# Vision tower on one core: the last Fourier layer's inverse at another map, the logits in banks of their own, the class tokens of all experts as one job

**Profile.** The page is one execution under the profiler, slowest core; times in us unless marked ns, Lnnn a source line. Parts: engine busy times, 40 slices in busy tenths (PEclk is TensorE's granted clock), DMA queues, the critical chain, the costliest instruction groups (busy, mean ns, idle before and its releaser), DMA issues.

```text
span 1483.5 us, 40347 instructions
## 1 busy us (share of the span) xinstructions
PE 1189.7 (80%) x18183; PEld 685.2 (46%) x18183; DVE 867.6 (58%) x1031; ACT 544.2 (37%) x787; POOL 305.7 (21%) x435
## 2 busy tenths in 40 slices
PE   3569699999959699999995969988899577744677
PEld 3334355555534355555553435545555352224652
DVE  6556276777737366666773736656666451057654
ACT  1135144454525334444442533434344360020150
POOL 5451042021323013210222301320203141100000
PEclk9789599999979799999997979989999888965698
DMA  6359989888318999999941899999996347920001
GB/s 150 80 141 233 235 237 220 202 216 191 100 39 218 226 300 339 322 340 311 292 153 38 223 223 319 362 288 294 294 302 187 100 163 250 398 69 9 2 0 29
DMA packets 162085, 300.22 MB, mean 202 GB/s; under 512 B 29416, under 2 KB 107640, under 8 KB 144692
## 3 DMA queue, kind: packets, MB, share of 16 engines
q1 hardware_dynamic: 146202, 260.73, 59.5%
q0 software_dynamic: 15712, 36.92, 9.6%
HBM read 150.22 MB, written 128.48 MB: 188 GB/s over the span
## 4 chain that ended last, share of the span: by engine, by line
PE 64%; DVE 10%; DMA 8%; ACT 7%; issue 5%; SPq 4%; POOL 1%; DVEq 0%; ACTq 0%; POOLq 0%
PE ps L1482 14%; PE ps L1518 12%; PE ps L1550 7%; PE ps L1538 6%; PE ps L1443 4%; PE ps L1412 4%; PE ps L1423 3%; PE ps L1507 3%; PE ps L1498 2%; DMA maps<-arena 2%; PE ps L1612 2%; ACT arena L1299 2%; SPq L1023 2%; DMA arena<-half_inverse 1%; DMA arena<-in_mode_w 1%
## 5 line engine op out<-in xcount | busy, mean ns | idle before, releaser
L1518 PEld LDWEIGHTS ps<-arena 48*128 48x128 f32 x3072 | 193.9, 199 | 127.6 <-issue 89.5
L1518 PE MATMUL ps<-arena 48*128 48x128 f32 x3072 | 214.2, 291 | 46.6 <-DMA arena<-half_inverse 35.6
L978 POOL DMA_DIRECT2D arena<-arena x210 | 121.3, 586 | 547.8 <-ACT arena L1316 546.8
L1299 ACT ACTIVATE arena<-ps,arena 128x1024 f32<-128x1024 f32 x96 | 112.4, 1202 | 252.6 <-PE ps L1518 223.7
L1308 ACT ACTIVATE ps<-ps 128x1024 f32<-128x1024 f32 x144 | 145.5, 1011 | 111.8 <-PE ps L1482 111.6
L1897 DVE STREAM_TRANSPOSE arena<-ps 128x1024 f32<-128x1024 f32 x96 | 177.3, 1932 | 0.6 <-PE ps L1538 0.5
L1482 PE MATMUL ps<-arena 32*32 32x512 f32 x2944 | 157.6, 623 | 5.9 <-issue 4.8
L1887 DVE STREAM_TRANSPOSE arena<-arena 128x2048 f32<-128x2048 f32 x64 | 144.2, 2291 | 25.0 <-issue 14.8
L1538 PE MATMUL ps<-arena 32*32 32x512 f32 x3072 | 151.1, 602 | 5.3 <-DVE arena L1887 3.4
L1550 PE MATMUL ps<-arena 128*64 128x96 f32 x2304 | 126.9, 262 | 32.5 <-DVE arena L1897 29.2
L1550 PEld LDWEIGHTS ps<-arena 128*64 128x64 f32 x2304 | 107.1, 145 | 89.9 <-issue 50.7
(11 more groups left out here) (306 smaller groups left out, 1374.5 us busy)
## 6 DMA issues: line engine op xcount, KB each, us to landing
half_inverse<-arena SPq DMA_DIRECT2D x144, 256.0 KB, 4.1
arena<-half_inverse SPq DMA_DIRECT2D x96, 384.0 KB, 9.9
maps<-arena SPq DMA_DIRECT2D x112, 256.0 KB, 4.1
maps<-inputs SPq DMA_DIRECT2D x112, 256.0 KB, 7.8
arena<-maps SPq DMA_DIRECT2D x28, 1024.0 KB, 12.4
maps<-arena SPq DMA_DIRECT2D x28, 1024.0 KB, 6.8
inputs<-maps SPq DMA_DIRECT2D x28, 1024.0 KB, 9.9
arena<-in_mode_w POOLq DMA_DIRECT2D x48, 384.0 KB, 6.4
```

Source lines behind the costliest of these rows:

```text
L978: eng.dma_start(dst, src).then_inc(modes_st[batch % 2] if part else last_st, 16)
L1299: nc.scalar.activation(half(h_out(l, q), h)[:, 1024 * pair:1024 * pair + 1024], ps[:, 2 * pair:2 * pair + 2, :].rearrange("p b n -> p (b n ...
L1518: last = nc.tensor.matmul(ps[:, b, at:at + 128], gtile[s][rows, 4 * b + 2 * h + n, :], iy[rows, :], start=False, stop=(i >= 2 and n == 1))
```

**Timings so far.**

| what | value |
|---|---|
| median of 3 runs | 1484.42 us (1478.5 to 1487.86) |
| the profiled execution itself | 1485.27 us |
| its span | 1483.5 us |
| TensorE busy | 1189.7 us (80%) |
| VectorE busy | 867.6 us (58%) |
| ScalarE busy | 544.2 us (37%) |
| GpSimd busy | 305.7 us (21%) |
| DMA, 1245 to 1262 us | 333 GB/s, busy share 0.97 |
| DMA, 1262 to 1290 us | 406 to 422 GB/s, busy share 1.00 to 1.02 |
| TensorE clock granted, 1317 to 1347 / 1347 to 1386 / 1386 to 1409 / 1409 to 1436 us | 0.55 / 0.56 / 0.77 / 0.88 |
| issue to landing, `projected_modes` to `kx_last` | 7.2 us (median of 4) |
| issue to landing, `projected_half` to `g_last` | 8.9 us (median of 8) |

**Task.**

```python
def tower(x, cls_tok, ...):                    # 64 images of 64 x 64
    v = concat([x, grid_x, grid_y]) @ p_w + p_b            # 32 channels
    for i in range(4):
        v = fourier_layer(v, W1[i], W2[i]) + v @ w_w[i] + w_b[i]     # 24 x 12 modes kept
        v = batch_norm(v) * bn_g[i] + bn_b[i]
        if i < 3: v = relu(v)
    h = v @ q_w + q_b                                      # [64, 64, 64]
    h = concat([cls_tok, h], axis=1)                       # [64, 65, 64]
    n1 = layernorm(h)
    k, v = head_norm_k(n1), head_norm_v(n1)                # 8 heads of 8
    h = h + n1 + n1 @ (k.T @ v / 65)                       # per head
    n2 = layernorm(h)
    probs = softmax(n2 @ router_w.T)                       # 8 experts, best 2, renormalised
    moe = n2
    for e in range(8):
        moe = moe + combine[:, e] * (gelu(n2 @ w1[e] + b1[e]) @ w2[e] + b2[e])
    return h + moe
```

**Patch.** It has four parts. In the last layer, the x transform of the projected modes moves from behind the seventh streamed map to behind the fourth, and the first half's inverse from behind the thirteenth to behind the tenth; the loads of `g_last` are issued by GpSimd and ScalarE, four each; ScalarE takes its fourth root ahead of the second half's evictions; GpSimd clears `cls_pad` instead of VectorE. In the second norm, the copy of the first token group to `n2r` and the subtraction that follows it stand ahead of the class tokens' steps on ScalarE and VectorE. The logits get PSUM banks 6 and 7 and are computed by group. In the experts' first layer, a pair of experts has two jobs instead of three, and the class tokens of all four pairs are one job at the end.

```diff
@@ jobs
-        (J_N1C, ..., J_N2T, J_N2T2, J_N2C, J_LOG,
-         J_UP) = range(14)
-        J_CT = J_UP + 12
+        (J_N1C, ..., J_N2T, J_N2T2, J_N2C,
+         J_UP) = range(13)
+        J_CT = J_UP + EXPERTS + 1
+        LOGITS = 6
@@ scalar_tokens
-            last_root(2, 32, 1)
             for k, (at, n) in zip((J_N2T, J_N2T2, J_N2C), PARTS):
                 evac(k, n2r[:, at:at + n], 128, n).then_inc(n2_high, 1)
-            wait_evacuated(act, J_LOG)
+                if k == J_N2T:
+                    last_root(2, 32, 1)
+            act.wait_ge(log_shifted, 1)
             nc.scalar.activation(g2, g1, ACT.Exp).then_inc(exp_out, 1)
 
             def gelu(p):
-                for i, (at, n) in enumerate(PARTS):
-                    k = J_UP + 3 * p + i
+                for i, (at, n) in enumerate(PARTS[0:2]):
+                    k = J_UP + 2 * p + i
...
+            def gelu_cls():
+                at, n = PARTS[2]
+                k = J_UP + EXPERTS
+                wait_full(act, k)
+                for p in range(EXPERTS // 2):
+                    last = nc.scalar.activation(hid[p][:, at:at + n], ps[:, bank(k), n * p:n * p + n], ACT.Gelu,
+                                                bias=b1[:, p:p + 1])
+                last.then_inc(job_ev[k % 2], 1)
@@ tensor_tokens
+            def logits(tiles):
+                for t in tiles:
+                    last = nc.tensor.matmul(ps[:, LOGITS:LOGITS + 2, :].rearrange("p b n -> p (b n)")
+                                            [:, 16 * t:16 * t + 16], n2r[:, 128 * t:128 * t + 128], router_r,
+                                            start=True, stop=True)
+                return last
             for i, (k, tiles) in enumerate(zip((J_N2T, J_N2T2, J_N2C), groups)):
+                if i == 2:
+                    wait_evacuated(pe, J_N2T)
+                    pe.wait_ge(parted, 4)
+                    logits(groups[0])
                 pe.wait_ge(n2_ready, i + 1)
                 begin(k)
...
+            wait_evacuated(pe, J_N2T2)
+            logits(groups[1])
             wait_evacuated(pe, J_N2C)
-            wait_evacuated(pe, J_N2T2)
-            pe.wait_ge(parted, 4)
-            begin(J_LOG)
-            for t in range(SLOTS):
-                ...
+            logits(groups[2]).then_inc(log_full, 1)
             def up(p):
-                for i, (at, n) in enumerate(PARTS):
-                    k = J_UP + 3 * p + i
+                for i, (at, n) in enumerate(PARTS[0:2]):
+                    k = J_UP + 2 * p + i
                     begin(k)
+                    if k == J_UP + 1:
+                        pe.wait_ge(log_read, 1)
...
+            def up_cls():
+                at, n = PARTS[2]
+                k = J_UP + EXPERTS
+                begin(k)
+                for p in range(EXPERTS // 2):
+                    for j, part in enumerate((w1h, w1l)):
+                        last = nc.tensor.matmul(ps[:, bank(k), n * p:n * p + n], part[:, 128 * p:128 * p + 128],
+                                                n2r[:, at:at + n], start=(j == 0), stop=(j == 1))
+                last.then_inc(job_full[k % 2], 1)
             for p in range(EXPERTS // 2):
                 up(p)
+            up_cls()
@@ vector_chain
             dve.wait_ge(fin_full, QUADS)
-            nc.vector.memset(cls_pad, 0.0).then_inc(pad_zero, 1)
...
+            def rest(i):
+                k, (at, n) = (J_N2T, J_N2T2, J_N2C)[i], PARTS[i]
+                dve.wait_ge(n2_high, i + 1)
+                src = ps[64:128, bank(k):bank(k) + 4, :].rearrange("p b n -> p (b n)")[:, 0:n]
+                nc.vector.tensor_tensor(n2r[64:128, at:at + n], src, n2r[64:128, at:at + n].bitcast(fp32),
+                                        ALU.subtract).then_inc(job_ev[k % 2], 1)
             last_norm(1, 16, 16)
+            rest(0)
             link(nc.vector.tensor_copy(h1[:, MAPS:COLS], hsum[:, MAPS:COLS]))
             wait_full(dve, J_CLS)
...
             last_norm(2, 32, 1)
-            for i, (k, (at, n)) in enumerate(zip((J_N2T, J_N2T2, J_N2C), PARTS)):
-                ...
             link(nc.vector.memset(comb3, 0.0))
-            wait_full(dve, J_LOG)
+            rest(1)
+            rest(2)
+            dve.wait_ge(log_full, 1)
...
             link(nc.vector.reduce_sum(e3(logits), both.rearrange("p (s i e) -> p s e i", i=2, e=EXPERTS), AX.X))
+            dve.sem_inc(log_read, 1)
@@ last layer
-        EARLY = 12
+        EARLY = 9
+        def last_tile(eng, t):
+            for r in range(4):
+                eng.dma_start(g_last[64 * t + r:64 * t + 4 * KY:4], line_d[:, t, r]).then_inc(gl_in[t], 16)
@@ gpsimd
-            for t in range(2):
-                for r in range(4):
-                    pool.dma_start(g_last[64 * t + r:64 * t + 4 * KY:4], line_d[:, t, r]).then_inc(gl_in, 16)
+            last_tile(pool, 0)
             pool.wait_ge(bank_ev, 8)
             store_lines(pool, 0)
             pool.wait_ge(line_st[0], 32)
             group_load(pool, 0)
+            pool.wait_ge(fin_full, QUADS)
+            nc.gpsimd.memset(cls_pad, 0.0).then_inc(pad_zero, 1)
@@ scalar
+            act.wait_ge(xl_st, 32)
+            last_tile(act, 1)
             act.wait_ge(q_read, 2)
-            act.wait_ge(xl_st, 32)
...
-            for i in range(3):
+            for i in range(4):
                 first_root(act, i)
             act.wait_ge(line_st[0], 32)
...
-            first_root(act, 3)
             scalar_tokens(act)
@@ tensor
-                if k == 6:
+                if k == 3:
                     pe.wait_ge(kl_in, 64)
...
                 if k == EARLY:
-                    pe.wait_ge(gl_in, 16 * 8)
+                    for t in range(2):
+                        pe.wait_ge(gl_in[t], 64)
                     last_inverse(0)
```

More of the change, by code:

```diff
@@ L280, in tower_kernel @@
         xl_real = sem("xl_real")
-        kl_in, xl_full, xl_ev, xl_st, gl_in = sem("kl_in"), sem("xl_full"), sem("xl_ev"), sem("xl_st"), sem("gl_in")
+        kl_in, xl_full, xl_ev, xl_st, gl_in = sem("kl_in"), sem("xl_full"), sem("xl_ev"), sem("xl_st"), sems("gl_in")
         stream_in, fin_full = sems("stream_in", 7), sem("fin_full")
@@ L339, in tower_kernel @@
         exp_out = sem("exp_out")
+        log_full, log_read, log_shifted = sem("log_full"), sem("log_read"), sem("log_shifted")
         spread_full, spread_ev = sem("spread_full"), sem("spread_ev")
@@ L343, in tower_kernel @@
         stored = sem("stored")
-        (J_N1C, J_KVC, J_N1T, J_KV, J_ATT, J_N1T2, J_KV2, J_ATT2, J_CLS, J_N2T, J_N2T2, J_N2C, J_LOG,
-         J_UP) = range(14)
-        J_CT = J_UP + 12
+        (J_N1C, J_KVC, J_N1T, J_KV, J_ATT, J_N1T2, J_KV2, J_ATT2, J_CLS, J_N2T, J_N2T2, J_N2C,
+         J_UP) = range(13)
+        J_CT = J_UP + EXPERTS + 1
         J_OUT = J_CT + 3
@@ L455, in gelu @@
                         .then_inc(job_ev[k % 2], 1)
+            def gelu_cls():
[6 more added lines that the diff above has]
+                last.then_inc(job_ev[k % 2], 1)
             for p in range(EXPERTS // 2):
                 gelu(p)
+            gelu_cls()
             evac(J_CT + 1, combt[:, 512:1024], 128, 512).then_inc(job_ev[(J_CT + 1) % 2], 1)
@@ L537, in tensor_tokens @@
                 last.then_inc(job_full[k % 2], 1)
+            wait_evacuated(pe, J_N2T2)
+            logits(groups[1])
             wait_evacuated(pe, J_N2C)
-            wait_evacuated(pe, J_N2T2)
-            pe.wait_ge(parted, 4)
-            begin(J_LOG)
-            for t in range(SLOTS):
-                last = nc.tensor.matmul(cols(J_LOG, slice(0, 128), 2048)[:, 16 * t:16 * t + 16],
-                                        n2r[:, 128 * t:128 * t + 128], router_r, start=True, stop=True)
-            last.then_inc(job_full[J_LOG % 2], 1)
+            logits(groups[2]).then_inc(log_full, 1)
             def up(p):
-                for i, (at, n) in enumerate(PARTS):
-                    k = J_UP + 3 * p + i
+                for i, (at, n) in enumerate(PARTS[0:2]):
+                    k = J_UP + 2 * p + i
                     begin(k)
+                    if k == J_UP + 1:
+                        pe.wait_ge(log_read, 1)
                     for j, part in enumerate((w1h, w1l)):
@@ L751, in vector_chain @@
             fall = falling.unsqueeze(1).broadcast_to([128, SLOTS, EXPERTS])
-            both = ps[:, bank(J_LOG):bank(J_LOG) + 2, :].rearrange("p b n -> p (b n)")[:, 0:2 * SLOTS * EXPERTS]
+            both = ps[:, LOGITS:LOGITS + 2, :].rearrange("p b n -> p (b n)")[:, 0:2 * SLOTS * EXPERTS]
             logits = h0[:, 0:264]
             link(nc.vector.reduce_sum(e3(logits), both.rearrange("p (s i e) -> p s e i", i=2, e=EXPERTS), AX.X))
+            dve.sem_inc(log_read, 1)
             link(nc.vector.reduce_max(s1, e3(logits), AX.X))
-            nc.vector.tensor_tensor(e3(g1), e3(logits), wide(s1), ALU.subtract).then_inc(job_ev[J_LOG % 2], 1)
-            wait_evacuated(dve, J_LOG)
```

(2 more changed lines are left out.)

**Forecast.** After about 1242 us, where alone the change acts, the kernel was taken as a single chain rather than a full engine. Gains of 10.5 + 4 + 1 + 7.5 = 23 us gave 1461 us, range 1450 to 1472.

**Effect.** Run time went down by 1.5%.

| what | before | after |
|---|---|---|
| median of 4 runs | 1483.86 us (1478.5 to 1487.86) | 1457.96 us (1453.53 to 1470.96) |
| ratio of the times | | 0.9848, 95% interval 0.9801 to 0.9896 |
| span of the profiled execution | 1483.5 us | 1451.7 us |
| ScalarE's copy of the projected modes starts (the last work untouched by the change) | 1239.48 us | 1226.66 us |
| from that copy to the end of the span, "the tail" | 244.0 us | 225.0 us |

What follows compares the result with a forecast made beforehand.

Steps and rivals of the forecast that it cites:

- The mode route: Last layer, modes to first inverse: x transform three maps earlier, about 8.5 us; load issues on two queues, about 2; gain 10.5.
- The forecast's own bounds: Last layer's x transform: its modes, issued until 1250.4 us, land some 7 to 9.5 us later; 8.5 counted.
- Clearing `cls_pad` early: Last layer: first token group's transposes (3.68 us) run while VectorE makes the norms; with first copy's wait about 4 us.
- the second group's tokens would just arrive in time: Last layer, root before second half's eviction: should just fit, tokens arriving in about 26 us against 27 needed.
- The logits: Second norm and logits: second transposes delayed 2.7 us, about half of the logits' 7.20 us behind evictions; gain 1 us.
- The experts' first layer: Alternating large jobs remove ScalarE's 1.95 us wait three times, last pair shortens; stage about 16 us, gain 7.5.
- The sum: Whole change: 10.5 + 4 + 1 + 7.5 = 23 us, so 1461 us.
- The strongest way to slower: Last layer: g_last loads land 12 us later among streamed maps; with low clock at gates about 1490 us; slower 0.03.

**Why the prediction was right in its size, and where its steps were off.**

The forecast was 1461 us (1450 to 1472), from a sum of 23 us; the median is 1457.96 us.

**The main cause.** Two parts of the change make the gain. In the last layer the modes reach the first half's inverse earlier (46.4 us behind ScalarE's copy of the projected modes instead of 59.0), and the first token group's transposes no longer stand behind VectorE's norms. In the experts' first layer ScalarE no longer waits 1.95 us for TensorE between the pairs of experts. A kernel with these two parts and without the logits' part has a tail (from ScalarE's copy of the projected modes to the end) of 224.6 us; the whole change has 225.0, the kernel before 244.0. Alone, the last layer's part gave 235.5 and the experts' part 237.6.

**The mode route: 10.5 us forecast, 8.4 measured at the norms (VectorE's first work on the first token group), by other terms than forecast.** The forecast took about 8.5 us from moving the x transform from behind the seventh map to behind the fourth, and 2 from issuing the loads of `g_last` on two queues. The x transform's result came 6.4 us earlier, since its modes landed 9.82 us behind their last issue. The forecast's own bounds, modes that land 7 to 9.5 us after 1250.4 us and an x transform that began at 1266.4, allow 6.5 to 9; it counted near the upper end. The store of that result and the loads, with issues on two queues, were shorter too, and the inverse started 12.6 us earlier. The forecast failed to price what the earlier start runs into: the first group's store now meets the streamed maps and takes 9.1 us from its issue to that of the load instead of 4.6, which gives 4.5 us back. With the x transform alone put back behind the seventh map, that took 4.5 us again, and the norms started 4.6 us later than after the change, not 8.8 as the inverse did; they still started 3.7 us earlier than before the change, behind an inverse that began as soon as the last load of `g_last` had landed. So at the norms the earlier x transform was worth 4.6 us and not 8.5, and the rest, for which the loads on two queues account, 3.7 us and not 2. With the inverse alone put back behind the thirteenth map, it started 10.1 us later and the norms only 4.3.

The Trainium skill, page "DMA: Bandwidth & Descriptors", section "Issuing engines are not separate DMA queues", says that transfers started by several engines share the same 16 DMA engines, so that starting them from several only saves issue time. The trace agrees in that the store slows among the maps. On the two queues it shows more than saved issue time, and the measurement decides: 16.2 us from the first issue to the inverse became 12.3 in the kernel with the x transform put back, 3.9 us less, while the eight issues on one queue took 4.0 us, and the four on GpSimd 2.1 us beside the four on ScalarE in 3.5. The maps' loads were issued at the same times behind the copy in both. A second rule of that page, in "Queues, rings and completion order", that a DMA engine takes packets from its queues in turn, would give loads in two queues a larger share beside the maps; no run here tests it apart. Nor does one tell it from the kind of queue: the page of the profile has ScalarE's loads in a queue called hardware_dynamic and GpSimd's in one called software_dynamic.

**Clearing `cls_pad` early: 4 us forecast, 2.6 measured, part of the difference lost to the clock.** The transposes of the first token group did move out of the way: from the norms to the reading of the key-value products it takes 25.4 us instead of 28.0. The step left TensorE's clock out: the products' matmuls, 2.80 us before at a mean granted clock of 0.70, now took 3.68 at 0.50, the lower of its two levels (1.2 of 2.4 GHz). In three other kernels with this part of the change they took 2.08 us at 1.00, and the stretch 23.7 us, 4.2 less than before. The early clearing was not run by itself. The forecast that the second group's tokens would just arrive in time held: its norms follow on the first group's work without a wait in both traces, and after the change the tokens had landed 1.3 us before.

**The logits: 1 us forecast, none resolved.** The step counted a delay of 2.7 us of the second transposes against half of the logits gone behind evictions. Both are in the trace: those transposes start 144.2 us behind the copy of the modes, where the kernel without the logits' part has them at 140.8, and the logits that are left behind the last subtraction take 2.66 us instead of 7.20. They about cancel: from the reading of the key-value products to that of the logits it takes 62.9 us after the change, and 62.9 to 64.8 in all four profiles with the logits' part, against 61.9 to 64.5 in the five without it. The unchanged kernel alone has 64.1 and 61.9 there, so a gain of 1 us can be neither shown nor ruled out. That the second transposes wait 5.89 us ahead of them and run for 6.08 us at a mean granted clock of 0.60 (5.03 us at 0.73 before) was not priced.

**The experts' first layer: 7.5 us forecast, 6.2 measured in the whole change and 7.1 with that part alone.** The mechanism is as forecast: the third, small job of every pair made large jobs follow each other in a bank that ScalarE had just left; with alternating large jobs ScalarE's wait per pair went from 1.95 to 0.35 us. The forecast's stage of "about 16" us is 17.4: ScalarE is busy for 15.58 us of it and waits for the rest, 0.79 us ahead of the second job and 0.34 or 0.35 us once in each pair after it, which the forecast took for nothing. The gain is counted from 23.6 us; the same stage took 25.8 in a second profile of the unchanged kernel, so it is known to about 2 us.

**The sum.** 8.4 + 2.6 + 1.0 (from there to the first Gelu) + 6.2 = 18.2 us; the gates' stages give 0.7, so 18.9 of the tail's 19.0. Of the 1.0 the kernel without the logits' part has 0.2, and the unchanged kernel's two profiles differ by 2.0 in that stretch. The median's 25.9 us is more, but the interval of the ratio, taken from 1483.86 us, reaches from 15.4 to 29.5 us, with 22.6 us for the ratio itself, and the kernel without the logits' part, with 11 runs, gained 18.6 (11.4 to 20.6). So the forecast's 23 us lies 4 above what the tail shows, and the time came out 3 below the forecast because the work ahead of the change was shorter in the runs compared (median less tail: 1233.0 us after, 1239.9 before). That is no merit of the sum.

**The strongest way to slower did not come.** It let the `g_last` loads land 12 us later; in all five kernels with the last layer's part they landed earlier, and the inverse that waits for them started 43.5 to 56.5 us behind the copy, against 59.0. The low clock in the gates' stages that it spoke of was there, 2.7 us worth, with the last layer's part alone, and not with both parts.

**What to carry to other kernels.**

When a transfer on the critical chain is started earlier, look at what the DMA engines carry at its new time: here an inverse behind an earlier map started 10.1 us sooner, 4.6 us of that went into a store that now shared the DMA with the streamed maps, and 4.3 were left at the norms. Where two engines hand PSUM banks to and fro, a small job between large ones can cost more than its own time, since it makes large jobs follow each other in the bank just left; gathering the small ones at the end made the stage ScalarE's (busy for 15.51 of 16.53 us). And read a change inside a varying kernel from a mark behind the untouched work, but not too finely: the unchanged kernel's timed runs spread over more than 20 us, its two profiled tails were 244.0 us each, and yet inside these two stages differed by 2.1 and 2.2 us in opposite directions.

**What the runs showed of the hardware that was not expected.**

The same 256 KB store on the same queue took from 3.7 us (DMA busy share 0.36 around it) to 8.3 and 11.1 us (among the streamed maps) to land. TensorE's mean granted clock, between its levels of 1.2 and 2.4 GHz, differed in stages of unchanged code: the gates' transposes took 5.2 us at 1.00 in eight profiles and 6.75 us at 0.75 in one, that of the kernel with the last layer's part alone; the first group's key-value products took 3.68 us at 0.50 in two of the five kernels with that part and 2.08 us at 1.00 in three; and for one and the same kernel the experts' first layer took 23.6 and 25.8 us in two profiles, at 0.93 and 0.84. The time ahead of the tail varied between 1222 and 1242 us from profile to profile.
